# Second tile's first layer issued in pieces between the second layer's products, with new engine orders and b_out added in the attention's eviction

## The edit

From the second step on, TensorE issues the first layer of the pair's second tile not as one run ahead of the second layer, but as four pieces between the products of the pair before, which is then in its second layer. The loops of VectorE, ScalarE, GpSimd and SyncE get new orders, and the rounded tile (q16) two buffers. The addition of b_out moves from GpSimd, after the reload, into the eviction of the attention's result; this eviction moves from ScalarE to VectorE and has two buffers instead of three, and b_out is loaded at the start.

```diff
-            ao = [sb(f"ao{i}", [128, D], F32, pa) for i in range(3)]
+            ao = [sb(f"ao{i}", [128, D], F32, pa) for i in range(2)]
+            bo = sb("bo", [128, D], F32, pa)
...
-        q16 = sb("q16", [128, D], F16)
+        q16 = [sb(f"q16_{i}", [128, D], F16) for i in range(2)]
...
-            def add_bo(t):
-                i = t % 2
-                if t == 0:
-                    g.wait_ge(bo_ld, 16)
-                g.wait_ge(ab_ld[i], 16 * (t // 2 + 1))
-                g.tensor_tensor(ab[i][:], ab[i][:], bo[:], op=ALU.add).then_inc(s_ab)
...
+            for p in range(NP + 2):
+                nxt, old = 2 * p + 2, 2 * p - 4
+                if p >= 2:
+                    statsf(p - 2)
+                if p + 1 < NP:
+                    stats2(nxt)
+                if p >= 2:
+                    store_y(old)
+                if p + 1 < NP:
+                    stats2(nxt + 1)
+                    stats3(nxt)
+                    stats3(nxt + 1)
+                if p >= 2:
+                    store_y(old + 1)
+                if p + 2 < NP:
+                    load_ab(nxt + 2)
+                    load_x_again(nxt + 2)
+                    load_ab(nxt + 3)
+                    load_x_again(nxt + 3)
...
+            s.dma_start(bo[:], bout_d).then_inc(bo_ld, 16)
...
             for p in range(NP):
-                transpose_a11(p)
-                if p + 1 < NP:
-                    transpose_q3(2 * p + 2)
-                    transpose_q3(2 * p + 3)
-                transpose_a21(p)
-                transpose_a12(p)
-                transpose_a22(p)
+                nxt = 2 * p + 2
+                if p < NP:
+                    transpose_a11(p)
+                if p + 1 < NP:
+                    transpose_q3(nxt)
+                if p < NP:
+                    transpose_a21(p)
+                    transpose_a12(p)
+                if p + 1 < NP:
+                    transpose_q3(nxt + 1)
+                if p < NP:
+                    transpose_a22(p)
...
+            def w1_chunk(ta, c):
+                if c == 0:
+                    t.wait_ge(qdT_ld[ta % 2], 16 * (ta // 2 + 1))
+                q = 4 * ta + c
+                if q >= 2:
+                    t.wait_ge(s_gel, q - 1)
+                mm = None
+                for j in range(DT):
+                    for hf in range(2):
+                        mm = t.matmul(
+                            psh[q % 2][:, 512 * hf:512 * (hf + 1)], qdT3[ta % 2][:, j, :],
+                            w1q3[:, j, 1024 * c + 512 * hf:1024 * c + 512 * (hf + 1)],
+                            start=(j == 0), stop=(j == DT - 1))
+                mm.then_inc(s_h)
+
             def w1(ta):
-                t.wait_ge(qdT_ld[ta % 2], 16 * (ta // 2 + 1))
                 for c in range(4):
-                    q = 4 * ta + c
-                    if q >= 2:
-                        t.wait_ge(s_gel, q - 1)
-                    mm = None
-                    for j in range(DT):
-                        for hf in range(2):
-                            mm = t.matmul(
-                                psh[q % 2][:, 512 * hf:512 * (hf + 1)], qdT3[ta % 2][:, j, :],
-                                w1q3[:, j, 1024 * c + 512 * hf:1024 * c + 512 * (hf + 1)],
-                                start=(j == 0), stop=(j == DT - 1))
-                    mm.then_inc(s_h)
+                    w1_chunk(ta, c)
 
             def product(bank, act, wt, first):
                 mm = None
@@ -671,21 +664,30 @@
                 mm.then_inc(s_w2)
 
             def w2(p):
+                nxt = 2 * (p + 1) + 1
                 t.wait_ge(a11_ld, 16 * (p + 1))
                 t.wait_ge(s_t4, 2 * p - 1)
                 product(P1, a11_3, b11, True).then_inc(s_w2)
+                if p + 1 < NP:
+                    w1_chunk(nxt, 0)
                 t.wait_ge(s_ssum, 4 * (p - 1) + 2)
                 if p == 1:
                     t.wait_ge(s_tw, 1)
                 t.wait_ge(s_t4, 2 * p)
                 product(P5, a21_3, tw1_3, True).then_inc(s_w2)
+                if p + 1 < NP:
+                    w1_chunk(nxt, 1)
                 t.wait_ge(s_ssum, 4 * (p - 1) + 3)
                 if p == 1:
                     t.wait_ge(s_tw, 2)
                 t.wait_ge(s_cp1, p)
                 product(P2, s2_3, tw2_3, False).then_inc(s_w2)
+                if p + 1 < NP:
+                    w1_chunk(nxt, 2)
                 t.wait_ge(a12_ld, 16 * (p + 1))
                 product(P1, a12_3, b21, False).then_inc(s_w2)
+                if p + 1 < NP:
+                    w1_chunk(nxt, 3)
                 if p == 1:
                     t.wait_ge(s_tw, 4)
                 t.wait_ge(s_p3, p)
@@ -699,6 +701,7 @@
             for s in range(NP + 1):
                 if s < NP:
                     w1(2 * s)
+                if s < 2:
                     w1(2 * s + 1)
                 if s == 1:
...
+            def attn_out(t):
+                v.wait_ge(s_a, t + 1)
+                if t == 0:
+                    v.wait_ge(bo_ld, 16)
+                if t >= 2:
+                    v.wait_ge(ao_st[t % 2], 16 * (t // 2))
+                v.tensor_tensor(ao[t % 2][:], psa[t % 2][:], bo[:], op=ALU.add).then_inc(s_ao)
...
                 for tt in range(TPB):
+                    attn_out(TPB * b + tt)
...
+            attn_out(NT - 4)
             max3(0)
             max3(1)
             scale3(0)
+            attn_out(NT - 3)
             quant3(0)
+            attn_out(NT - 2)
             quant3(1)
-            for s in range(NP + 2):
-                a, na, oa = 2 * s, 2 * (s + 1), 2 * (s - 2)
...
+            for p in range(NP + 2):
+                cur, nxt, old = 2 * p, 2 * p + 2, 2 * p - 4
+                if p >= 2:
+                    stats_f(old + 1)
+                if p + 1 < NP:
+                    resid(nxt)
+                if 2 <= p <= NP:
+                    sum_s3(p - 1)
+                if p + 1 < NP:
+                    resid(nxt + 1)
+                if p == 2:
+                    build_t3()
+                if p + 1 < NP:
+                    r2_of(nxt)
+                if p < NP:
+                    max_h(cur, 0)
+                if 2 <= p <= NP:
+                    sum_s1(p - 1)
+                if p >= 2:
+                    out(old)
+                if p < NP:
+                    max_h(cur, 1)
+                    max_h(cur, 2)
+                if 2 <= p <= NP:
+                    sum_s2(p - 1)
+                if p < NP:
+                    max_h(cur, 3)
+                if p + 1 < NP:
+                    r2_of(nxt + 1)
+                if p < NP:
+                    scale4(cur)
+                if 2 <= p <= NP:
+                    sum_s4(p - 1)
+                if p >= 2:
+                    out(old + 1)
+                if p < NP:
+                    max_h(cur + 1, 0)
+                if 2 <= p <= NP:
+                    p3_add(p - 1)
+                if p + 1 < NP:
+                    max3(nxt)
+                if p < NP:
+                    max_h(cur + 1, 1)
+                    quant4(cur, 0)
+                    max_h(cur + 1, 2)
+                if p + 1 < NP:
+                    max3(nxt + 1)
+                    scale3(p + 1)
+                if p < NP:
+                    max_h(cur + 1, 3)
+                    scale4(cur + 1)
+                if p == 0:
                     build_t1()
-                if s == 1:
+                if p == 1:
                     build_t2()
                     build_t4()
-                if s == 2:
-                    build_t3()
-                if late:
-                    p3_add(s - 1)
-                if prep:
-                    quant3(na)
-                    quant3(na + 1)
-                if run:
-                    quant4(a + 1, 0)
-                    quant4(a + 1, 1)
-                if late:
-                    c22_add(s - 1)
-                if 1 <= s <= NP:
-                    stats_f(2 * (s - 1))
+                if p < NP:
+                    quant4(cur, 1)
+                if p + 1 < NP:
+                    quant3(nxt)
+                if 2 <= p <= NP:
+                    c22_add(p - 1)
+                if p + 1 < NP:
+                    quant3(nxt + 1)
+                if 1 <= p <= NP:
+                    stats_f(2 * p - 2)
+                if p < NP:
+                    quant4(cur + 1, 0)
+                    quant4(cur + 1, 1)
...
-            def attn_out(t):
-                a.wait_ge(s_a, t + 1)
-                if t >= 3:
-                    a.wait_ge(ao_st[t % 3], 16 * (t // 3))
-                a.activation(ao[t % 3][:], psa[t % 2][:], AF.Identity, bias=zerov[:],
-                             scale=1.0).then_inc(s_ao)
...
-            attn_out(NT - 4)
+            centre(1)
+            round3(0)
             store_ao(NT - 4)
-            centre(1)
-            attn_out(NT - 3)
+            round3(1)
...
+            for p in range(NP + 2):
```

(165 more changed lines are left out.)

## The computation

```python
def attn(x):                       # x: layer-normalised rows, B=32, L=2048, D=1024
    gu = gamma * (x @ W_in.T + b_in)
    h_t = lam * h_(t-1) + gu_t     # scan along L, lam = exp(lambda_log)
    return h @ W_out.T + b_out + x
def ffn(x):                        # H = 4096, quant_act: 127 levels by the row's largest value
    h = gelu(quant_act(x) @ ternary(w1).T)
    return quant_act(h) @ ternary(w2).T
x = x + layernorm(attn(layernorm(x)))
x = x + layernorm(ffn(x))
```

## Baseline

| | before |
|---|---|
| time, median of 3 runs (lowest to highest) | 2531.46 us (2505.43 to 2535.06) |
| profiled execution, its own time | 2505.31 us |
| its span on the slowest core | 2503.8 us (cores: 2475.3 to 2503.8) |
| TensorE matmul (PE) busy | 2268.7 us, 91% |
| VectorE (DVE) busy | 1744.3 us, 70% |
| ScalarE (ACT) busy | 1207.7 us, 48% |
| GpSimd (POOL) busy | 793.3 us, 32% |
| chain that ended last | PE 59%, DVE 16%, issue 10%, DMA 8%, ACT 4% |

### Its profile

How to read it: one execution, slowest core, us unless ns; L and a number is a source line. 1 busy time by engine, 2 the same in 40 slices (tenths; PEclk the granted TensorE clock), 3 DMA queues, 4 the chain that set the end, 5 groups by cost and what they waited for, 6 DMA issues and landing times.

```text
span 2503.8 us, 33624 instructions; the slowest of 8 cores (2475.3 to 2503.8 us)
## 1 busy us (share of the span) xinstructions
PE 2268.7 (91%) x10260; PEld 1229.0 (49%) x10260; DVE 1744.3 (70%) x2367; ACT 1207.7 (48%) x1157; POOL 793.3 (32%) x1158
## 2 busy tenths in 40 slices
PE   5999999988768899999999999999999999999995
PEld 4787777767423344444444444444444444444442
DVE  4344776677678877777777777777776767777742
ACT  4775776545343444444444444444544444445430
POOL 2222343233322333333333333333333333333201
PEclk9887999989889999999999999999999999999998
DMA  8866778546243344453344444333444444344331
GB/s 259 275 194 209 221 255 272 199 161 242 87 103 66 97 123 103 100 119 93 101 102 126 103 106 111 93 102 101 116 108 101 104 104 100 98 105 111 84 76 43
DMA packets 401250, 329.97 MB, mean 132 GB/s; under 512 B 341424, under 2 KB 341552, under 8 KB 401072
## 3 DMA queue, kind: packets, MB, share of 16 engines
q1 hardware_dynamic: 354416, 158.89, 29.1%
q0 software_dynamic: 36288, 132.14, 14.5%
q10 hardware_dynamic: 10368, 36.78, 3.8%
HBM read 176.76 MB, written 67.11 MB: 97 GB/s over the span
## 4 chain that ended last, share of the span: by engine, by line
PE 59%; DVE 16%; issue 10%; DMA 8%; ACT 4%; POOL 2%; DVEq 1%; ACTq 0%; POOLq 0%; SPq 0%
PE psh L639 20%; PE psB L648 17%; PE psA L648 13%; PE psu L613 6%; DMA xr<-x 3%; PE psa L594 3%; DVE ab L818 3%; DMA wst<-w2T 2%; ACT hb L1196 2%; DVE R L951 2%; DVE bn L821 1%; DVE s L906 1%; DVE bn L822 1%; DMA wi_stg<-winT 1%; DVE tw L954 1%
## 5 line engine op out<-in xcount | busy, mean ns | idle before, releaser
L639 PE MATMUL psh<-w1q,qdT 128*128 128x512 fp8e4 x4096 | 916.2, 385 | 110.1 <-ACT hb L1196 83.7
L639 PEld LDWEIGHTS psh<-w1q,qdT 128*128 128x128 f16 x4096 | 403.7, 99 | 617.8 <-issue 155.7
L1196 ACT ACTIVATE hb<-psh,zerov,g 128x1024 f32<-128x1024 f32 x256 | 304.6, 1203 | 484.6 <-PE psh L639 480.8
L874 DVE TENSOR_REDUCE mxh<-hb 128x1 f32<-128x1024 f32 x256 | 309.5, 1209 | 23.3 <-ACT hb L1196 20.5
L613 PE MATMUL psu<-lnT,winTr 128*128 128x512 f32 x1024 | 260.5, 416 | 38.8 <-ACT gu L1105 34.0
L1203 ACT ACTIVATE hb<-hb,magic,a 128x2048 f16<-128x2048 f32 x128 | 266.6, 2083 | 5.2 <-DVE a L894 4.9
L594 PE MATMUL psa<-woutTr,yT 128*128 128x512 f32 x1024 | 265.1, 414 | 4.0 <-DVE yT L733 4.0
L384 POOL TENSOR_TENSOR gsq<-g 128x2 f32<-128x2 f32 x32 | 34.7, 1086 | 709.7 <-DVE mvf L947 709.7
L613 PEld LDWEIGHTS psu<-lnT,winTr 128*128 128x128 f32 x1024 | 208.0, 205 | 88.5 <-issue 44.2
L648 PE MATMUL psA<-w2q,a 128*128 128x512 fp8e4 x1056 | 240.1, 381 | 8.4 <-ACT t L1223 8.4
L648 PE MATMUL psB<-tw,a 128*128 128x512 fp8e4 x992 | 224.2, 379 | 0.0
(11 more groups left out here) (104 smaller groups left out, 2877.7 us busy)
## 6 DMA issues: line engine op xcount, KB each, us to landing
stg<-w1T SPq DMA_DIRECT2D x64, 512.0 KB, 9.0
aoscr<-ao ACTq DMA_DIRECT2D x64, 512.0 KB, 8.6
ab<-aoscr POOLq DMA_DIRECT2D x64, 512.0 KB, 4.4
R<-x POOLq DMA_DIRECT2D x64, 512.0 KB, 6.7
y<-R POOLq DMA_DIRECT2D x64, 512.0 KB, 3.0
xr<-x POOLq DMA_DIRECT2D x60, 512.0 KB, 11.9
stg<-w2T SPq DMA_DIRECT2D x32, 512.0 KB, 9.3
wst<-w2T SPq DMA_DIRECT2D x32, 512.0 KB, 6.6
```

The source lines that it names most:

```text
L639: mm = t.matmul(psh[q % 2][:, 512 * hf:512 * (hf + 1)], qdT3[ta % 2][:, j, :], w1q3[:, j, 1024 * c + 512 * hf:1024 * c + 512 * (hf + 1)], ...
L874: v.tensor_reduce(mxh[:, m + c:m + c + 1], hb[t % 2][:, 1024 * c:1024 * (c + 1)], axis=AX.X, op=ALU.max, apply_absolute_value=True).then_i ...
L1196: a.activation(hb[t % 2][:, 1024 * c:1024 * (c + 1)], psh[q % 2][:], AF.Gelu, bias=zerov[:], scale=g3[:, t % 4:t % 4 + 1]).then_inc(s_gel)
```

## Timing with the edit

Change in run time: -3.1%.

The changed kernel took 2429.93 us (median of 4 runs, 2421.69 to 2730.51; before 2518.44 in the same comparison). The ratio to the kernel before is 0.9694, with a 95% interval of 0.9636 to 0.9753: about 3% faster. One execution of 2730.51 us was disturbed and is left out of the ratio.

The account below looks back on a forecast made before the run. TensorE was taken to bound the feed-forward part; 73 us less idle, less 10 for new waits, plus 8 at the handover, less 5 for the eviction, gave about 66 us off 2505.3: 2440 us, range 2410 to 2490.

Parts of the forecast that it names:

- The place of the wait: Feed-forward steps: ScalarE's second normalisation waits 5.27 us for VectorE's output add, the GELU comes late, TensorE loses 2.60 us.
- What cures it: Feed-forward steps: 3.6 us products between the second tile's pieces, plus the blocking operation moved where a GELU has time.
- The size of the gain per step: Feed-forward steps: TensorE's idle time falls by 2.5 us in some 29 steps, 73 us.
- new waits: Feed-forward part: 10 us taken off the gain for waits the change would add.
- The handover to the feed-forward part: Where the attention hands over: 8 us won, as b_out's load and add leave the path.
- The eviction on VectorE: Attention, bound by TensorE: 64 operations of about 1.2 us move to VectorE; 5 us lost.
- The strongest way against it: Feed-forward steps: next quantised tile, some 5 us to spare, misses by 3 to 5 us each step; about 2560 us.

## Looking back

### Why the change was faster, and where the prediction was off

**The main cause.** ScalarE works through its list in the written order. In the kernel before, the two last normalisations of an earlier pair stood ahead of the GELUs of pieces 1 and 2 of the new tile, whose pieces count from 0 to 3. In the step read from the trace the second of them waited 5.27 us for VectorE's output add, so the two PSUM buffers of the hidden layer stayed full and TensorE stood still for 2.7 us in each step, 83.7 us in all. The changed order puts them behind the GELUs of pieces 1 and 3. With that move alone in the kernel before, the wait fell to 3.4 us and the time fell from 2505.4 to 2425.6 us (medians of one comparison, ratio 0.9697, 0.9636 to 0.9757). The whole change has 0.9694. The step of the feed-forward part went from 55.1 to 52.4 us by the move alone and to 52.0 by the whole change.

**The place of the wait: right.** The prediction named this wait, its blocking operation and TensorE as the bound, and all three stand in the traces.

**What cures it: half wrong.** The prediction credited two things together, the products between the second tile's pieces and the new place of the normalisation. Only the second is needed. With the interleaving undone and the new place kept, the kernel took 2421.54 us (0.9657, 0.9617 to 0.9697) and TensorE was busy 600 of 600 us in the middle of the run. With the interleaving kept and the old place restored it took 2462.08 us (0.9827, 0.9761 to 0.9894), with 33.4 us of waits for the GELU left. So a product between the pieces hides a late GELU in part; not making it late needs no hiding. The output add that the normalisation waits for is what frees the one buffer that both tiles of a pair share; whether a second such buffer would do as well was not tried.

**The size of the gain per step: too small.** The prediction took 2.5 us in 29 steps, 73 us, less 10 us for new waits. Between 860 and 2400 us of the kernel before, TensorE was idle 76 of 1540 us, 2.7 us in each of 28 steps. After, between 860.8 and 2351 us, it was busy all of 1490.20 us. The step fell by 3.1 us, 0.4 us more than the idle time; where these 0.4 us come from is not shown (the granted clock was 0.99 of full speed before and 1.00 after). No new wait appeared in the steps, so the 10 us were not needed. From 55.1 to 52.0 us over 30 steps is 94 us, where 63 were counted.

**The handover to the feed-forward part: the term was right, but the slowest core did not get it.** The prediction took 8 us off, as b_out's load and add left the path. The same work can be timed in all kernels: from TensorE's first matmul of the first layer to the start of the seventh tile it does the first layer of six tiles and the second layer of two pairs. Before, this took 175.6 to 178.5 us on the eight cores (176.1 on the slowest). With b_out's move alone it took 167.3 to 171.7, on the mean 7.6 us less. In the changed kernel it took 164.1 to 165.6 us on cores 0 to 3, but 178.7 to 180.0 on cores 4 to 7, and core 5 is the slowest. Core 5 waited less there than the slowest core before (19.9 against 32.3 us), but its first 128 matmuls took 35.08 instead of 29.47 us. The third column from the end is the granted clock, as a share of full speed, in the same stretch on core 5, then on core 0:

```profile
700.00:760.00 60.00, 43.08 (x159) 17.41 (x158) 43.55 (x60) 24.79 (x20) 10.92 (x23) 0.72 0.35 80
700.00:760.00 60.00, 42.40 (x187) 18.57 (x186) 45.37 (x63) 30.64 (x24) 11.78 (x24) 0.86 0.41 102
```

In the four kernels made from the changed one (normalisation put back, interleaving undone, three buffers, one eviction moved) every core took between 163.5 and 170.6 us. So the low clock is one that this execution had on half its cores, and not a thing that the change brings each time; why it fell there is not shown.

**The eviction on VectorE: far too small.** The prediction counted 5 us lost, as the attention is bound by TensorE. In the four kernels with the moved eviction the feed-forward part started at 676.3 us on the mean of cores and kernels, in the two without it at 657.0 us: 19 us. With b_out's move alone the kernel was slower, 1.0056 (1.0036 to 1.0075), although it won 7.6 us in the handover and 0.4 us in each step. The timeline of the changed kernel shows the cost in one block:

```profile
417.52 0.33 ACTq L1133 DMA_DIRECT2D aoscr<-ao  x1
...
427.93 1.23 DVE L750 TENSOR_TENSOR ao<-psa,bo 128x1024 f32<-128x1024 f32 x1 [3.92 <-DMA aoscr<-ao]
...
434.79 1.28 DVE L736 TENSOR_TENSOR_SCAN yT<-lamx,yT,gu 128x512 fp32r<-128x512 f32 x1
...
437.10 8.22 PE L602 MATMUL psu<-lnT,winTr 128*128 128x512 f32 x29 [4.77 <-ACT gu L1122]
```

The block's fourth eviction finds both buffers of the result unstored, since the second tile's store, issued at 417.52, has not landed. VectorE waits 3.92 us, then does the ternary work and the statistics that stand behind the eviction, and scans only at 434.79. TensorE then waits 4.77 us for a scaled activation. With this eviction moved behind the next block's second scan, and its store issued two scalings later, VectorE's waits for the stores between 63 and 640 us fell from 51.7 to 22.2 us on the mean of the cores, and TensorE's waits for the scaled activations from 50.5 to 39.3 us, with the same number of evictions; the kernel before has 22.5 us of the latter. The feed-forward part started at 655.8 us instead of 673.3, in part because more cores had a high clock. So the place of the eviction costs a good part of the time. How much of the rest belongs to VectorE's 78 us of added work stays open.

**The strongest way against it: did not happen.** The prediction feared that the next quantised tile would be late, with 5 us to spare. In one step of the changed kernel its transpose was issued at 1528.68 us, and the first layer started without a wait at 1534.22: 5.5 us were there, and they were enough.

In sum, 94 us were won in the steps of the slowest core, 12 us were lost ahead of them and 2 won behind; the span fell by 83.7 us, from 2503.8 to 2420.1, where 66 us were forecast. The time came near the forecast in part by luck: the gain in the steps was counted 31 us too small, and against it stood a loss in the attention counted too small and a handover that a low clock spoiled on the slowest core.

**What such a gap can mean.** The same gap in every step on the engine that should be full can mean too few buffers: so the Trainium skill, "Perfetto Trace Analysis", section "Identifying Performance Opportunities", in the paragraph on consistent bubbles. Here TensorE did wait for a PSUM buffer, 83.7 us in all, but these buffers are two in all these kernels, and the gap went with the order of another engine's work.

### What to carry to other kernels

When the bound engine waits for an engine that is half idle, look at what stands ahead of the releasing instruction in that engine's own order: an operation there that waits for a third engine is the cause, and moving it behind the releasing ones may be worth more than a new schedule of the bound engine. Test the smallest of a change's parts alone, as one of them may carry all of the gain and another may cost some. Moving an operation onto an engine is priced not by its duration alone, but also by what it waits for and what stands behind it in the order. Compare a stage on all cores before calling it unchanged: on the slowest core alone, a low clock hid a gain that the others show.

### What was not expected of the hardware

VectorE's small operations were slowed while GpSimd added 128x1024 tiles of its own (2.39 us each). Between 1000 and 1900 us, a 128x2 scaling and the unrounding of the quantised tile in the kernel before, then in the one with b_out's move alone (groups by line: busy, mean ns):

```profile
L899 DVE TENSOR_SCALAR hb<-hb 128x2048 f16<-128x2048 f16 x66 | 58.7, 890 | 16.3 <-ACT hb L1203 16.3
L857 DVE TENSOR_SCALAR g<-cl,sw 128x2 f32<-128x2 f32 x16 | 20.0, 1249 | 0.0
```

```profile
L893 DVE TENSOR_SCALAR hb<-hb 128x2048 f16<-128x2048 f16 x66 | 45.5, 689 | 15.6 <-ACT hb L1190 15.3 <-issue 0.3
...
L851 DVE TENSOR_SCALAR g<-cl,sw 128x2 f32<-128x2 f32 x17 | 3.9, 228 | 0.3 <-ACT hb L1183 0.3
```

The scaling fell from 1249 to 228 ns and the unrounding from 890 to 689 ns when the adds were gone. The mean of the scaling hides two kinds: over the whole run its median was 229 ns with the adds, and its longest 2418 ns, about as long as one add. The Trainium skill, "Perfetto Trace Analysis", section "Optimizing Scalar/DVE Operations", says that GpSimd and VectorE share a read port of SBUF, so moving work between the two might not help. This trace agrees as far as the slowing goes, 1249 against 228 ns. That the port is the cause, no run here singles out. The slowing cost little time, because VectorE's lateness at that place was not what TensorE waited for: without the adds TensorE's wait for the GELU was 83.4 us, as before, and the step 54.7 instead of 55.1 us.
